# Decaying attention of a first layer: TensorE, ScalarE and VectorE staggered by one group of 288 tokens

## What was changed

Every step becomes a function of a group. TensorE and VectorE go through `first`, `both` and `last`: TensorE forms the products of group g + 1, the scores of group g, the values of group g + 1, the sums of group g. VectorE follows in the same stagger, and ScalarE goes group by group, with the copy of the values at the end of a group's step. The instructions themselves, their operands, tiles and the waits on semaphores are the same. The diff cut to its core:

```diff
+    def staggered(engine, first, both, last):
+
+        first(0, 0)
+        with engine.Fori(0, GROUPS // 2 - 1) as i:
+            both(2 * i, 0)
+            both(2 * i + 1, 1)
+        both(GROUPS - 2, 0)
+        last(GROUPS - 1, 1)
...
+            def products(g, j):
+                pe.wait_ge(S["out"], g + 1)
+                for q, wt in enumerate((w["Wqk"], w["Wff"])):
+                    for c in range(2):
+                        last = nc.tensor.matmul(ps(j, q)[:, 0:N], wt[:, c, :], x[:, c, span(g, N)],
+                                                start=c == 0, stop=c == 1)
+                last.then_inc(S["products"], 1)
+
+            def values(g, j):
+                pe.wait_ge(S["copied"], g + 1)
+                for p in range(4):
+                    for c in range(2):
+                        last = nc.tensor.matmul(ps(j, 2 + p // 2)[0:PAIR, (p % 2) * D:(p % 2) * D + D],
+                                                s[f"x{j}"][:, c, p * PAIR:p * PAIR + PAIR], w["Wv"][:, c, :],
+                                                start=c == 0, stop=c == 1)
+                last.then_inc(S["values"], 1)
+
+            def scores(g, j):
+                pe.wait_ge(S["qk"], g + 1)
+                for p in range(4):
+                    last = nc.tensor.matmul(ps(j, 0)[0:PAIR, p * PAIR:p * PAIR + PAIR],
+                                            s[f"k{j}"][:, p * PAIR:p * PAIR + PAIR],
+                                            s[f"q{j}"][:, p * PAIR:p * PAIR + PAIR], start=True, stop=True)
+                last.then_inc(S["scores"], 1)
+
+            def sums(g, j):
+                pe.wait_ge(S["masked"], g + 1)
+                pe.wait_ge(S["v_copied"], g + 1)
+                nc.tensor.matmul(ps(j, 3)[0:P, 0:N], m.ones[0:PAIR, 0:P],
+                                 s[f"score{j}"].rearrange("p a b -> p (a b)"), start=True, stop=True)
+                for c in range(2):
                     for p in range(4):
-                        for c in range(2):
-                            last = nc.tensor.matmul(ps(j, 2 + p // 2)[0:PAIR, (p % 2) * D:(p % 2) * D + D],
-                                                    s[f"x{j}"][:, c, p * PAIR:p * PAIR + PAIR], w["Wv"][:, c, :],
-                                                    start=c == 0, stop=c == 1)
-                    last.then_inc(S["values"], 1)
-                for j in range(2):
-                    g = 2 * i + j
-                    pe.wait_ge(S["qk"], g + 1)
-                    for p in range(4):
-                        last = nc.tensor.matmul(ps(j, 0)[0:PAIR, p * PAIR:p * PAIR + PAIR],
-                                                s[f"k{j}"][:, p * PAIR:p * PAIR + PAIR],
-                                                s[f"q{j}"][:, p * PAIR:p * PAIR + PAIR], start=True, stop=True)
-                    last.then_inc(S["scores"], 1)
-                for j in range(2):
-                    g = 2 * i + j
-                    pe.wait_ge(S["masked"], g + 1)
-                    pe.wait_ge(S["v_copied"], g + 1)
-                    nc.tensor.matmul(ps(j, 3)[0:P, 0:N], m.ones[0:PAIR, 0:P],
-                                     s[f"score{j}"].rearrange("p a b -> p (a b)"), start=True, stop=True)
-                    for c in range(2):
-                        for p in range(4):
-                            last = nc.tensor.matmul(ps(j, 1 + c)[0:P, p * PAIR:p * PAIR + PAIR],
-                                                    s[f"v{j}"][:, p, c * P:c * P + P], s[f"score{j}"][:, p, :],
-                                                    start=True, stop=True)
-                    last.then_inc(S["sums"], 1)
+                        last = nc.tensor.matmul(ps(j, 1 + c)[0:P, p * PAIR:p * PAIR + PAIR],
+                                                s[f"v{j}"][:, p, c * P:c * P + P], s[f"score{j}"][:, p, :],
+                                                start=True, stop=True)
+                last.then_inc(S["sums"], 1)
+
+            def first(g, j):
+                products(g, j)
+                values(g, j)
+
+            def both(g, j):
+                products(g + 1, 1 - j)
+                scores(g, j)
+                values(g + 1, 1 - j)
+                sums(g, j)
+
+            def last(g, j):
+                scores(g, j)
+                sums(g, j)
+
+            staggered(pe, first, both, last)
...
+            def step(g, j):
+                act.wait_ge(S["products"], g + 1)
+
+                nc.scalar.activation(s[f"forget{j}"], ps(j, 1)[:, 0:N], ACT.Exp, bias=s["negb"],
+                                     scale=-1.0).then_inc(S["e"], 1)
+                act.wait_ge(S["min"], g + 1)
+                nc.scalar.activation(s[f"neg{j}"], s[f"neg{j}"], ACT.Exp).then_inc(S["exp"], 1)
+                act.wait_ge(S["u"], g + 1)
+                nc.scalar.activation(s[f"forget{j}"], s[f"forget{j}"], ACT.Ln).then_inc(S["log"], 1)
+                act.wait_ge(S["clip"], g + 1)
+
+                nc.scalar.activation(s[f"cum{j}"], s[f"cum{j}"], ACT.Exp, scale=w["sign"]).then_inc(S["decay"], 1)
+                act.wait_ge(S["values"], g + 3)
+                for q in range(2):
+                    last = nc.scalar.activation(s[f"v{j}"][:, 2 * q:2 * q + 2, :],
+                                                r4(ps(j, 2 + q)[0:PAIR, 0:2 * D], 2), ACT.Copy)
+                last.then_inc(S["v_copied"], 1)
...
+                    step(2 * i + j, j)
...
+            def gates(g, j):
...
+            def decays(g, j):
...
+            def scaled(g, j):
...
+            def mask(g, j):
...
+            def divide(g, j):
...
+            def first(g, j):
+                gates(g, j)
+                decays(g, j)
+                scaled(g, j)
+
+            def both(g, j):
+                gates(g + 1, 1 - j)
+                mask(g, j)
+                decays(g + 1, 1 - j)
+                scaled(g + 1, 1 - j)
+                divide(g, j)
+
+            def last(g, j):
+                mask(g, j)
+                divide(g, j)
+
+            staggered(dve, first, both, last)
```

More of the change, by code:

```diff
@@ L496, in _ @@
             pe.wait_ge(m.loaded, m.due)
-            with pe.Fori(0, GROUPS // 2) as i:
-                for j in range(2):
-                    g = 2 * i + j
-                    pe.wait_ge(S["out"], g + 1)
-                    for q, wt in enumerate((w["Wqk"], w["Wff"])):
-                        for c in range(2):
-                            last = nc.tensor.matmul(ps(j, q)[:, 0:N], wt[:, c, :], x[:, c, span(g, N)],
-                                                    start=c == 0, stop=c == 1)
-                    last.then_inc(S["products"], 1)
-                    pe.wait_ge(S["copied"], g + 1)
-                    for p in range(4):
-                        for c in range(2):
-                            last = nc.tensor.matmul(ps(j, 2 + p // 2)[0:PAIR, (p % 2) * D:(p % 2) * D + D],
-                                                    s[f"x{j}"][:, c, p * PAIR:p * PAIR + PAIR], w["Wv"][:, c, :],
-                                                    start=c == 0, stop=c == 1)
-                    last.then_inc(S["values"], 1)
-                for j in range(2):
-                    g = 2 * i + j
-                    pe.wait_ge(S["qk"], g + 1)
-                    for p in range(4):
-                        last = nc.tensor.matmul(ps(j, 0)[0:PAIR, p * PAIR:p * PAIR + PAIR],
-                                                s[f"k{j}"][:, p * PAIR:p * PAIR + PAIR],
-                                                s[f"q{j}"][:, p * PAIR:p * PAIR + PAIR], start=True, stop=True)
-                    last.then_inc(S["scores"], 1)
-                for j in range(2):
-                    g = 2 * i + j
-                    pe.wait_ge(S["masked"], g + 1)
-                    pe.wait_ge(S["v_copied"], g + 1)
-                    nc.tensor.matmul(ps(j, 3)[0:P, 0:N], m.ones[0:PAIR, 0:P],
-                                     s[f"score{j}"].rearrange("p a b -> p (a b)"), start=True, stop=True)
-                    for c in range(2):
-                        for p in range(4):
-                            last = nc.tensor.matmul(ps(j, 1 + c)[0:P, p * PAIR:p * PAIR + PAIR],
-                                                    s[f"v{j}"][:, p, c * P:c * P + P], s[f"score{j}"][:, p, :],
-                                                    start=True, stop=True)
-                    last.then_inc(S["sums"], 1)
@@ L567, in _ @@
             nc.vector.tensor_scalar(s["negb"], w["bf"], -1.0, None, ALU.mult).then_inc(S["negb"], 1)
[L568 to L616, removed]
@@ new lines, in gates @@
+            def gates(g, j):
+                dve.wait_ge(S["products"], g + 1)
+                nc.vector.tensor_scalar(s[f"neg{j}"], ps(j, 0)[:, 0:N], 0.0, None, ALU.min).then_inc(S["min"], 1)
+                dve.wait_ge(S["e"], g + 1)
+                nc.vector.tensor_scalar(s[f"forget{j}"], s[f"forget{j}"], 1.0, 1e6, ALU.add, ALU.min
```

(33 more changed lines are left out.)

## The program it belongs to

```python
q = (jax.nn.elu(x @ Wq) + 1.0) * scale
k = jax.nn.elu(x @ Wk) + 1.0
v = x @ Wv
forget = jax.nn.sigmoid(x @ Wf + bf)
log_f = jnp.log(jnp.clip(forget, 1e-06, None))
log_f_cum = jnp.clip(jnp.cumsum(log_f, axis=1), -20.0, 20.0)
exp_neg = jnp.exp(-log_f_cum)
exp_pos = jnp.exp(log_f_cum)
kv = k[..., :, None] * v[..., None, :]
cum_kv = jnp.cumsum(exp_neg[..., None] * kv, axis=1)
Mstate = exp_pos[..., None] * cum_kv
z = exp_pos * jnp.cumsum(exp_neg * k, axis=1)
numerator = jnp.einsum('blm,blmd->bld', q, Mstate)
denominator = jnp.einsum('blm,blm->bl', q, z)[..., None] + 1e-06
h = numerator / denominator
```

## The kernel as it stood

| what | value |
|---|---|
| time, median of 3 runs | 2936.8 us (2935.87 to 2942.21) |
| the profiled execution: time, span | 2945.87 us, 2944.1 us |
| TensorE (PE) busy | 2369.3 us, 80% |
| weight loads of TensorE (PEld) busy | 1574.7 us, 53% |
| VectorE (DVE) busy | 1370.0 us, 47% |
| ScalarE (ACT) busy | 1097.1 us, 37% |
| GpSimd (POOL) busy | 1006.6 us, 34% |
| granted TensorE clock, mean | 0.882 of full |
| this stage: first product to end of the last division | 85.06 to 191.14 us |

### One profiled run, no edit

How to read it: one execution, slowest core, us unless ns; L and a number is a source line. 1 busy time by engine, 2 the same in 40 slices (tenths; PEclk the granted TensorE clock), 3 DMA queues, 4 the chain that set the end, 5 groups by cost and what they waited for, 6 DMA issues and landing times. The chain is left out here.

```text
span 2944.1 us, 41359 instructions
## 1 busy us (share of the span) xinstructions
PE 2369.3 (80%) x11142; PEld 1574.7 (53%) x11142; DVE 1370.0 (47%) x2376; ACT 1097.1 (37%) x2374; POOL 1006.6 (34%) x943
## 2 busy tenths in 40 slices
PE   7876489889799978968886777775399996996895
PEld 5653366555355455734453333334288874884785
DVE  2555643312688632320366999994011113775111
ACT  0234121143666531242356666654122223231232
POOL 0000432200266410000002888883344331444565
PEclk9777797799799989989986999996699997998897
DMA  3001100001000022000000000000265543000675
GB/s 135 11 25 32 37 1 0 24 16 45 0 1 0 1 74 62 0 18 3 8 6 0 1 0 0 0 0 27 78 174 161 164 131 96 9 11 4 164 179 146
DMA packets 82759, 135.82 MB, mean 46 GB/s; under 512 B 31273, under 2 KB 61773, under 8 KB 79266
## 3 DMA queue, kind: packets, MB, share of 16 engines
q1 hardware_dynamic: 61888, 117.54, 12.5%
q0 software_dynamic: 20800, 17.47, 3.9%
HBM read 112.85 MB, written 22.11 MB: 46 GB/s over the span
## 5 line engine op out<-in xcount | busy, mean ns | idle before, releaser
L3226 DVE TENSOR_TENSOR scratch<-scratch,psum 128x512 f32<-128x512 f32 (+1 forms) x116 | 73.9, 637 | 488.4 <-ACT scratch L3204 488.4
L2222 POOL TENSOR_TENSOR scratch<-scratch 128x864 f32<-128x864 f32 x128 | 257.2, 2012 | 31.2 <-DVE scratch L2276 28.3
L2276 DVE TENSOR_TENSOR_SCAN scratch<-psum,scratch 128x864 f32<-128x864 f32 x128 | 250.4, 1957 | 22.3 <-POOL scratch L2202 4.3
L1344 POOL TENSOR_TENSOR scratch<-full,scratch 128x576 f32<-128x576 f32 x96 | 134.8, 1404 | 272.7 <-ACT scratch L1300 249.5
L3152 PE MATMUL psum<-scratch,full 128*128 128x256 f32 (+1 forms) x928 | 212.9, 373 | 0.0
L2175 ACT ACTIVATE psum<-full,rates 128x280 f32 (+1 forms) x384 | 170.4, 486 | 113.7 <-DVE scratch L2276 113.7
L2101 PE MATMUL psum<-scratch,identity 128*128 128x512 f32 (+1 forms) x512 | 209.3, 533 | 0.0
L3152 PEld LDWEIGHTS psum<-scratch,full 128*128 128x128 f32 (+1 forms) x928 | 162.2, 188 | 39.3 <-issue 27.7
L3071 POOL DMA_INDIRECT scratch<-rows,scratch x108 | 102.7, 951 | 214.1 <-PE psum L3134 187.4
L3204 ACT ACTIVATE scratch<-psum 128x512 f32<-128x512 f32 (+1 forms) x116 | 64.7, 557 | 247.3 <-PE psum L3156 247.3
L3167 PE MATMUL psum<-full,scratch 128*128 128x192 f32 (+1 forms) x928 | 154.6, 326 | 0.0
(11 more groups left out here) (458 smaller groups left out, 4767.4 us busy)
## 6 DMA issues: line engine op xcount, KB each, us to landing
full<-a_w SPq DMA_DIRECT2D x24, 1152.0 KB, 5.2
full<-f_Wgu SPq DMA_DIRECT2D x22, 696.0 KB, 6.1
full<-a_w SPq DMA_DIRECT2D x24, 576.0 KB
full<-f_W SPq DMA_DIRECT2D x16, 576.0 KB, 4.1
full<-f_Wdown SPq DMA_DIRECT2D x22, 348.0 KB
sums<-zeros SPq DMA_DIRECT2D x24, 288.0 KB
scratch<-patches SPq DMA_DIRECT2D x8, 864.0 KB, 4.4
full<-sums SPq DMA_DIRECT2D x24, 288.0 KB, 6.2
```

Of the source, the lines that this page charges most:

```text
L1344: nc.gpsimd.tensor_tensor(s[f"b{p % 2}"], delta[:, part(p):part(p) + 1, span(i, N)].broadcast_to([128, 2, N]), s[f"bc{p % AHEAD}"], ALU.mu ...
L2222: nc.gpsimd.tensor_tensor(s[f"b{q % 2}"], s["dtx"], s[f"bc{q % 2}"].broadcast_to([128, C, N]), ALU.mult).then_inc(S["b"], 1)
L2276: nc.vector.tensor_tensor_scan(flat(s[f"h{q % 2}"]), a[q % 2], flat(s[f"b{q % 2}"]), 0.0, ALU.mult, ALU.add).then_inc(S["scan"], 1)
```

## Forecast, written ahead of the run

The prediction took TensorE's work and its standing still, by turns, as the bounds. Fill and drain of 27 us plus six periods of 14.2 us gave a 112 us stage, 6 us more, so 2943 us, range 2929 to 2960 us.

## Timing with the edit

The edit cost 0.52% of the run time.

| | before | after |
|---|---|---|
| median of 4 runs | 2937.16 us (2935.87 to 2942.21) | 2952.86 us (2950.89 to 2956.68) |
| ratio | | 1.0052, 95% interval 1.0034 to 1.0069 |
| profiled execution: time, span | 2945.87, 2944.1 us | 2950.89, 2949.1 us |
| this stage, first product to last division | 106.08 us | 120.77 us |
| rest of the span | 2838.0 us | 2828.3 us |

The kernel became 0.5% slower, 15.7 us by the medians of four runs each. The stage alone grew by 14.7 us. So the stage is what to look at.

The account below looks back on a forecast made before the run.

Parts of the forecast that it names:

- Where the wait moves: TensorE ahead of each group's products: it waits for the division, 3.4 us, with hand-overs 3.6 us, per group.
- no arithmetic goes: In the changed stage: the stagger removes none of the arithmetic.
- The idle brings the clock down: TensorE after each wait: 3.6 us idle mostly lowers the clock, as 4.26 us had, leaving products slow, 4.2 us.
- the period: One group's turn on TensorE in the stage: about 14.2 us, products slow, values and sums mixed; old period 12.6 us.
- the sum that had been worked out for the low level throughout: One period at 1.2 GHz: products 4.2, scores 1.1, values 5.5, sums 3.65, wait 3.6, together 18 us.
- the fill and drain: Stage outside its six periods: about 19.5 us to the first group's end and 7.5 us, together 27 us.
- the stated range: Whole kernel: 2929 to 2960 us around the predicted 2943 us.
- The case for the other side: Shorter idle leaves TensorE's clock at 2.4 GHz: period 11.5 us, stage 96 us, kernel 2927 us; chance of faster 0.25.

## Looking back

### Why the prediction was right in its way and short in its size

**The main cause.** The stagger hid TensorE's one wait per pair of groups (4.26 us ahead of the scores) and put another ahead of the products of every group but the first two: they write banks of PSUM, the memory that matmuls write, which the division of the group two before still reads, and TensorE's order had nothing left to do meanwhile. Six such waits of 3.6 us, 21.6 us in all, and one of 3.1 us ahead of the last sums replaced four of 4.26 us. TensorE's time not busy in the stage rose by 7.2 us, and its busy time for the same matmuls by 7.5 us, because the granted clock fell from 0.70 to 0.61. Both have one origin. When the wait was cut to 0.66 us by using other PSUM banks, with the order of work kept, the stage took 73.4 us instead of 120.8, and the kernel 2908.6 us, 1.3% below the kernel before, which took 2943.7 us in the same comparison. When the wait was left as it was but filled with matmuls that serve nothing, the stage took 91.6 us and the kernel 2926.1 us, 0.7% below.

**Where the wait moves: right.** The prediction named the division as the new exposed step, with 3.4 us and hand-overs 3.6; the trace has six waits of 3.51 to 3.62 us. That no arithmetic goes was right too: the stage has 400 matmul records before and after.

**The idle brings the clock down: right, and shown.** The prediction expected 3.6 us of idle to lower the clock, as 4.26 us had. After every one of the six waits the products took 4.10 to 4.20 us, where 2.10 us is the full rate. 2.4 GHz and 1.2 GHz are the two levels, and the filled wait shows that the idleness brings it down: with it gone, the clock read 1.00 over a whole period of 11.05 us, filler included. The Trainium skill's page "TensorE: Matmul & The Clock Gate", section "HAM oscillation — how this bites in real kernels", describes this pattern for waits on transfers: the pause between two bursts throttles the clock again, so each burst begins at the low rate. The trace agrees, with a wait on VectorE in place of a transfer. The Trainium skill's same page, section "A second HAM failure mode: psum-queue depth-cycling", tells of a clock that goes up and down because TensorE pauses briefly and often while it cycles through PSUM banks. The trace agrees as far as the waits of 3.6 us go, with periods at 0.50 to 0.77; with waits of 0.66 us for the same reuse of banks the clock stayed at 1.00 over a whole period.

**The term that was too small: the period.** The prediction put a period at 14.2 us on average, products slow and values and sums mixed. The six periods measured 17.80, 16.03, 17.79, 12.95, 17.68 and 12.73 us, 15.83 on average. In three of them the clock did not come up at all: values took 5.39 us and sums 1.17 and 2.73 us, as in the sum that had been worked out for the low level throughout (18 us). Six times 1.63 us is 9.8 us; the fill and drain (up to the first such wait, and behind the sixth period), put at 27 us, came to 18.27 + 7.52 = 25.8 us. That leaves the stage at 120.8 us instead of 112, and the kernel at +15.7 us instead of +6, inside the stated range. The kernel before had already shown how long the clock can stay low, which a mixed period leaves out. These are two stretches of it behind a wait of 4.26 us, first scores and sums, then the next products (stretch, its us, busy us of PE, PEld, DVE, ACT and POOL, granted clock, DMA share, GB/s):

```profile
152.01:161.53 9.52, 9.43 (x53) 8.32 (x53) 5.06 (x9) 0.00 (x0) 0.00 (x0) 0.50 0.00 0
161.53:165.52 3.99, 3.99 (x8) 2.75 (x9) 3.17 (x4) 0.00 (x0) 0.00 (x0) 0.50 0.00 0
```

There, too, the clock stayed at 0.50 for 13.5 us of almost unbroken matmuls, and came up only in the values behind them; a new period at that rate holds 14.2 us of matmuls, and then the next wait comes. Why the clock came up in three of the six periods and not in the others stays open: the new order also puts the narrow scores between the wide products and values, and no run tested that by itself.

**The case for the other side.** It had the clock at 2.4 GHz throughout with the wait in place: a period of 11.5 us, the stage 96 us, the kernel 2927 us. The filled wait comes close to this case and shows the sum a little too long: six periods of 11.0 us each, 66.0 us instead of 69, and 25.6 us for fill and drain instead of 27, so the stage took 91.6 us. That kernel was 17.6 us faster than the kernel before, where the sum had 10 us; its 2926.1 us lies so near to 2927 us only because the kernel before took 2943.7 us in that comparison, 6.5 us more than in that of the change. In the changed kernel the condition, the clock at 2.4 GHz throughout, did not occur.

### What to carry to other kernels

Before TensorE's order is staggered, follow each PSUM bank from its last reader to the next writer: the wait that is hidden ahead of one step can open at the reuse of a bank, and, as here, before every group instead of once per pair. Count an idle stretch of TensorE of some microseconds not only by its length, but by what the matmuls after it take at half the clock; here the clock cost more (29.2 us of the stage) than the wait itself (18.1 us). A reader's first step can free a bank much earlier than its last one, if the operands are laid out so that the next writer needs that bank alone: here that cut the wait from 3.6 to 0.66 us.

### What the runs showed of the hardware

Work that serves nothing made the stage 24% shorter (120.77 to 91.56 us), since it held the clock at 0.95 in place of 0.61. The clock did not come up in three periods although TensorE was busy for 14.2 of 17.8 us, almost without a break between two waits; in two other periods it rose behind the products (scores 0.73 us instead of 1.23), so the same steps of a group took from 12.95 to 17.80 us within one run. Pauses of up to 0.66 us left the clock at 1.00, and after pauses of 3.08 us and more it was low, each time in the traces of this stage. The matmuls do not all feel it alike: values went from 2.82 to 5.39 us, a factor of 1.9, the scores from 0.73 to 1.23 us, a factor of 1.7.
